# Low-rank matmuls padded to 128 rows, and four moves in TensorE's order

### What does this kernel compute?

```python
xn = _layernorm(x)
# attention
q = _rope((hidden_states @ Wq).reshape(B, S, 32, 128).transpose(0, 2, 1, 3))
blocks = kv_cache[block_table]
...
scores = jnp.einsum('bhsd,bhtd->bhst', q, K) / jnp.sqrt(jnp.float32(HEAD_DIM))
attn = jax.nn.softmax(scores, axis=-1)
ctx = jnp.einsum('bhst,bhtd->bhsd', attn, V)
return ctx.transpose(0, 2, 1, 3).reshape(B, S, H) @ Wo
...
# linear layer, x = xn as 8192 x 4096
out = jnp.einsum('bsd,od->bso', hidden_states, W) + b
probs = jax.nn.softmax(x @ gate_w.T + gate_b, axis=-1)
routing_weights, selected = jax.lax.top_k(probs, 1)
routing_weights = routing_weights / jnp.sum(routing_weights, axis=-1, keepdims=True)
lora_outputs = jnp.stack([x @ A[:r, :].T @ B[:, :r].T for r in (8, 16, 32, 64)], axis=1)
...
x = x + attention + out + selected low-rank output
```

### Which lines change?

The low-rank operands `u_m` and `btc` grow from 64 to 128 partitions, whose upper half is set to zero once at the start. The first projection's slab is loaded in four quarters, each with a semaphore; 16 of its matmuls go between the transposes of row blocks 6 and 7, and the key transposes move 16 matmuls back. The second chunk of keys is put into `p_ctx` instead of `p_sc`, and VectorE copies it out. FILL_FIRST starts its projections with the second tile. In the last head the threshold transpose goes from tile 50 to 55, the spread from 61 to 62, and VectorE's parts likewise. In the output stage, six blocks of piece 0 and three of piece 1 come ahead of the last head's row sums.

```diff
-FILL_FIRST = [0] * 8 + [1] * 8 + [2] * 32 + [1] * 16
+FILL_FIRST = [0, 1, 2, 2] + [1] * 12 + [2] * 23 + [1] * 25
...
-    u_m = sb("u_m", [64, R], BF16)
+    u_m = sb("u_m", [128, R], BF16)
-    btc = [sb(f"btc{i}", [64, 512], BF16) for i in range(2)]
+    btc = [sb(f"btc{i}", [128, 512], BF16) for i in range(2)]
...
-    p_key = [p_sc[c][:, :].bitcast(BF16) for c in range(2)]
+    p_key = [p_sc[1][:, :].bitcast(BF16), p_ctx[:, :].bitcast(BF16)]
...
-            if u == 0:
-                t.wait_ge(s_wq[jq % 2], 16 * (jq // 2 + 1))
+            if jq == 0:
+                if half == 0 and dc % 8 == 0:
+                    t.wait_ge(s_q0[dc // 8], 16)
+            elif u == 0:
+                t.wait_ge(s_wq[jq % 2], 16 * ((jq + 1) // 2))
...
-        for u in range(32):
+        for r in range(7):
+            transpose_rows(r)
+        t.wait_ge(s_e0, 8)
+        t.wait_ge(s_e1, 8)
+        for u in range(16):
+            project(0, u)
+        transpose_rows(7)
+        for u in range(16, 32):
             project(0, u)
         t.wait_ge(s_e0, 16)
         t.wait_ge(s_e1, 16)
+        for u in range(32, 48):
+            project(0, u)
         transpose_first_keys(0)
-        for u in range(32, 64):
+        for u in range(48, 64):
             project(0, u)
         transpose_first_keys(1)
...
-                if j == 31 and tt == 50:
+                if j == 31 and tt == 55:
                     threshold_transpose()
-                if j == 31 and tt == 61:
+                if j == 31 and tt == 62:
                     threshold_spread()
...
-        for k in range(64):
+        order = [(0, range(6)), (1, range(6)), (0, range(6, 8)), (1, range(6, 8))]
+        order += [(k, range(8)) for k in range(2, 64)]
+        for k, rows in order:
...
             if k == 4:
                 t.wait_ge(s_cl, 48)
+                t.wait_ge(s_zr, 3)
...
-            for pos in range(8):
+            for pos in rows:
+                if k == 1 and pos == 3:
+                    spread_sums(31)
...
                     elif pos == 6:
-                        spread_sums(31)
                         t.wait_ge(s_ex, DEN[31] + 1)
...
+        v.memset(u_m[64:128, :], 0.0).then_inc(s_zr, 1)
+        for b in btc:
+            v.memset(b[64:128, :], 0.0).then_inc(s_zr, 1)
...
-                    if g == 13:
+                    if g == 14:
                         threshold_rows()
-                    if g == 15:
-                        mask_ranks()
...
+                if j == 31 and g == 15:
+                    mask_ranks()
...
-        slab(0)
+        for i in range(4):
+            a, b = i * 1024, (i + 1) * 1024
+            g.dma_start(out=wq_t[0][:, a:b], in_=wq_h.ap()[0:128, a:b]).then_inc(s_q0[i], 16)
         gather_k(0, 0)
         gather_k(0, 1)
+        slab(1)
         gather_v(0, 0)
-        slab(1)
         gather_v(0, 1)
```

More of the change, by code:

```diff
@@ L85, in build @@
     s_wq = [sem(f"s_wq{i}") for i in range(2)]
+    s_q0 = [sem(f"s_q0{i}") for i in range(4)]
     s_pq, s_rp, s_qr = sem("s_pq"), sem("s_rp"), sem("s_qr")
@@ L89, in build @@
     s_kt = [sem(f"s_kt{i}") for i in range(4)]
-    s_tp, s_kp, s_kc = sem("s_tp"), sem("s_kp"), sem("s_kc")
+    s_tp, s_kp, s_kc, s_kd = sem("s_tp"), sem("s_kp"), sem("s_kc"), sem("s_kd")
     s_sc, s_ex, s_cx, s_ev = sem("s_sc"), sem("s_ex"), sem("s_cx"), sem("s_ev")
@@ L100, in build @@
     s_xi = [sem(f"s_xi{i}") for i in range(4)]
-    s_xb, s_oe = sem("s_xb"), sem("s_oe")
+    s_xb, s_oe, s_zr = sem("s_xb"), sem("s_oe"), sem("s_zr")
     s_out = [sem(f"s_out{i}") for i in range(4)]
@@ L189, in build, with transpose_rows @@
     KT_key = KT[:, :].rearrange("p (c t i q) -> p c t q i", c=4, t=8, i=128)
-    p_key = [p_sc[c][:, :].bitcast(BF16) for c in range(2)]
+    p_key = [p_sc[1][:, :].bitcast(BF16), p_ctx[:, :].bitcast(BF16)]
     xT_dst = xnT[:, :].rearrange("p (c s) -> p c s", c=DC)
     def tensor_program(t):
-        t.wait_ge(s_idb, 16)
-        t.wait_ge(s_ms, 2)
-        for r in range(8):
+        def transpose_rows(r):
             t.wait_ge(s_n, r + 1)
@@ L229, in transpose_first_keys @@
             tr.then_inc(s_kp, 1)
-        for u in range(32):
+        t.wait_ge(s_idb, 16)
+        t.wait_ge(s_ms, 2)
+        for r in range(7):
[6 more added lines that the diff above has]
+        for u in range(16, 32):
             project(0, u)
@@ L243, in scores @@
                 t.wait_ge(s_qr, 2 * j + 2)
-            if j == 0 and tt in (0, 1, 16):
-                t.wait_ge(s_kc, 2 if tt == 0 else 4)
+            if j == 0 and tt == 0:
+                t.wait_ge(s_kc, 2)
+            elif j == 0 and tt == 16:
+                t.wait_ge(s_kd, 2)
             elif j % 4 == 0 and tt % 16 == 0:
@@ L258, in context @@
                 t.wait_ge(s_ev, 2 * j)
+            elif tc == 0:
+                t.wait_ge(s_kd, 2)
             if j % 4 == 0 and tc % 16 == 0:
@@ L411, in split_mid @@
             s.copy(a_mid, accm[:, :])._wait_ge(s_r1, j + 1).then_inc(s_hi, 1)
[L413 to L418, removed]
+        for half in range(2):
+            s.copy(KT_key[:, 0, 4 * half:4 * half + 4],
+                   p_key[0][:, half * 1024:(half + 1) * 1024
+                            ].rearrange("p (t q i) -> p t q i", t=4, q=2)
+                   )._wait_ge(s_kp, 1).then_inc(s_kc, 1)
         s.wait_ge(s_qr, 2)
@@ L483, in take_gates @@
                             ALU.add)._wait_ge(s_pq, 65 + half)
-            v.tensor_copy(u_m[:, a:b], pq[64:128, :]).then_inc(s_um, 1)
+            v.tensor_copy(u_m[0:64, a:b], pq[64:128, :]).then_inc(s_um, 1)
         def thresholds():
@@ L518, in mask_ranks @@
                 v.wait_ge(s_um, 3 + 2 * half)
-                v.tensor_mul(u_m[:, a:b], u_m[:, a:b], mask[:, :]).then_inc(s_um, 1)
+                v.tensor_mul(u_m[0:64, a:b], u_m[0:64, a:b], mask[:, :]).then_inc(s_um, 1)
         def transpose_k(h, c):
@@ L529, in vector_program @@
             rotate(0, half)
+        for half in range(2):
+            v.tensor_copy(KT_key[:, 1, 4 * half:4 * half + 4],
+                          p_key[1][:, half * 1024:(half + 1) * 1024
+                                   ].rearrange("p (t q i) -> p t q i", t=4, q=2)
+                          )._wait_ge(s_kp, 2).then_inc(s_kd, 1)
         def accumulate(j, g):
@@ L685, in gpsimd_program @@
                     g.wait_ge(s_po, 8 * (oc - 1))
-                g.dma_start(out=btc[oc % 2][:, :],
+                g.dma_start(out=btc[oc % 2][0:64, :],
                             in_=bm_h.ap()[:, oc * 512:(oc + 1) * 512]).then_inc(s_b2[oc % 2], 16)
```

### Where does the old version spend its time?

One profiled execution on the slowest core, in us unless ns is written; L12 is line 12 of the kernel. 1 busy time (PEld: TensorE's weight loads), 2 busy tenths in 40 slices (PEclk: granted clock), 3 DMA queues, 4 the chain that ended last, 5 costly groups with the idle time before them and its releaser, 6 DMA issues.

```text
span 3283.9 us, 37114 instructions; the slowest of 8 cores (3278.3 to 3283.9 us)
## 1 busy us (share of the span) xinstructions
PE 3223.4 (98%) x14961; PEld 1451.0 (44%) x14961; DVE 2203.1 (67%) x1652; ACT 2228.1 (68%) x2293; POOL 164.0 (5%) x173
## 2 busy tenths in 40 slices
PE   4999999999999999999999999999899999999999
PEld 3444444444444444444444444444344444444444
DVE  6688989998998999899999989998701100110111
ACT  6799999999999999999999999999700000000000
POOL 0100100000010010001001000000000000000000
PEclk9999999999999999999999999999999999999999
DMA  9500421330142033015104202400465545654651
GB/s 258 90 17 17 74 44 24 49 62 17 26 73 44 17 50 60 17 36 84 23 17 67 43 17 46 68 17 17 95 160 128 124 88 121 130 121 78 133 131 52
DMA packets 182307, 224.30 MB, mean 68 GB/s; under 512 B 136688, under 2 KB 137336, under 8 KB 167288
## 3 DMA queue, kind: packets, MB, share of 16 engines
q0 software_dynamic: 23824, 135.80, 24.1%
q1 hardware_dynamic: 158312, 86.14, 10.0%
HBM read 316.78 MB, written 25.17 MB: 104 GB/s over the span
## 4 chain that ended last, share of the span: by engine, by line
PE 95%; DVE 2%; ACT 1%; SPq 1%; DMA 1%; issue 1%; DVEq 0%
PE p_q L217 14%; PE p_sc L358 13%; PE p_sc L249 13%; PE p_sc L252 13%; PE p_ctx L262 13%; PE p_ctx L264 13%; PE p_ctx L358 7%; PE p_q L358 7%; DVE acc L534 1%; SPq L716 1%; DVE st L451 0%; DMA xr<-x 0%; ACT xnf L382 0%; PE p_sc L273 0%; PE p_sc L277 0%
## 5 line engine op out<-in xcount | busy, mean ns | idle before, releaser
L427 ACT ACTIVATE ex<-p_sc 128x1024 bf16<-128x1024 f32 x2048 | 2025.4, 1024 | 81.6 <-PE p_sc L252 41.2
L534 DVE TENSOR_TENSOR acc<-acc,pair 128x2048 f32<-128x2048 f32 x480 | 1097.0, 2285 | 3.3
L249 PE MATMUL p_sc<-qt,KT 128*128 128x512 bf16 x2048 | 778.7, 380 | 3.8 <-DVE qt L477 2.2
L252 PE MATMUL p_sc<-qt,KT 128*128 128x512 bf16 x2048 | 777.8, 380 | 0.0
L262 PE MATMUL p_ctx<-ex,V 128*128 128x512 bf16 x2048 | 777.0, 379 | 0.3 <-ACT ex L427 0.3
L264 PE MATMUL p_ctx<-ex,V 128*128 128x512 bf16 x2048 | 776.9, 379 | 0.0
L217 PE MATMUL p_q<-xnT,wq_t 128*128 128x512 bf16 x2112 | 735.7, 380 | 0.2 <-DVE t L476 0.2
L570 DVE TENSOR_TENSOR pair<-ex 128x2048 bf16<-128x2048 bf16 x480 | 586.3, 1221 | 200.7 <-ACT ex L427 197.1
L611 DVE TENSOR_TENSOR KT<-p_sc,xin 128x512 f32<-128x512 f32 x32 | 22.1, 692 | 680.3 <-PE p_sc L358 678.8
L249 PEld LDWEIGHTS p_sc<-qt,KT 128*128 128x128 bf16 x2048 | 200.3, 98 | 280.7 <-ACT ex L427 38.8
L217 PEld LDWEIGHTS p_q<-xnT,wq_t 128*128 128x128 bf16 x2112 | 206.9, 98 | 250.0 <-issue 2.0
(11 more groups left out here) (111 smaller groups left out, 1900.7 us busy)
## 6 DMA issues: line engine op xcount, KB each, us to landing
wq_t<-wq POOLq DMA_DIRECT2D x33, 1024.0 KB, 10.1
xr<-x SPq DMA_DIRECT2D x16, 1024.0 KB, 10.3
xin<-x SPq DMA_DIRECT2D x64, 256.0 KB, 10.2
out<-KT SPq DMA_DIRECT2D x64, 256.0 KB, 9.5
KT<-ktr SPq DMA_DIRECT2D x480, 32.0 KB
wq_t<-wf POOLq DMA_DIRECT2D x13, 1024.0 KB, 8.5
V<-wo POOLq DMA_DIRECT2D x13, 1024.0 KB, 8.0
wq_t<-wo POOLq DMA_DIRECT2D x13, 1024.0 KB, 8.8
```

Source lines behind the costliest of these rows:

```text
L249: m0 = t.matmul(p_sc[i % 2][:, 0:512], kt, q[:, 0:512], start=True, stop=True)
L252: t.matmul(p_sc[i % 2][:, 512:1024], kt, q[:, 512:1024], start=True, stop=True).then_inc(s_sc, 1)
L427: s.activation(ex[:, e:e + R], p_sc[i % 2][:, :], AF.Exp, scale=ISQ)._wait_ge(s_sc, i + 1).then_inc(s_ex, 1)
L534: v.tensor_add(acc[:, :], acc[:, :], pair[g % 3][:, :])._wait_ge(s_pr, 8 + 16 * j + g + 1).then_inc(s_ac, 1)
```

### What were the times without the change?

| what | value |
|---|---|
| time, median of 3 runs | 3285.45 us |
| the profiled execution's own time | 3285.64 us |
| its span (slowest core; all cores 3278.3 to 3283.9) | 3283.9 us |
| TensorE (PE) busy | 3223.4 us, 98% |
| ScalarE (ACT), VectorE (DVE) busy | 2228.1 us (68%), 2203.1 us (67%) |
| granted TensorE clock, 80 to 100 us | 0.91 |
| granted TensorE clock, 2370 to 2380 us | 0.83 |
| starts of consecutive matmuls after the wait for the thresholds | 2345.04, 2345.47, 2345.89, 2346.32 us |
| starts of the first and the ninth score matmul | 90.91, 95.12 us |
| copy of the first weight slab (1024 KB): issue, time to landing | 59.86 us, 10.1 us |
| third reload of `ctx` (2560 KB): issue, time to landing | 2397.83 us, 15.8 us |

### What was expected?

The prediction took TensorE, busy for 98% of the span where the change acts, to set the end. Five terms of 13.7, 6, 6.5, 3 and 2.5 us sum to 31.7 us less: 3254 us, range 3245 to 3266.

### Faster or slower?

New time over old: 0.9937, so faster.

| | kernel before | changed kernel |
|---|---|---|
| time, median of 20 runs | 3311.68 us | 3288.61 us |
| lowest | 3283.95 us | 3261.54 us |
| six lowest runs | 3283.95 to 3286.88 us | 3261.54 to 3263.75 us |

The ratio is 0.9937, with a 95% interval of 0.9908 to 0.9966: the change makes the kernel faster, by about 0.6 to 0.7%. Between the six lowest runs of each kernel lie 22.6 us by their medians (3284.9 and 3262.3 us). The forecast was 31.7 us less and a time of 3254 us, with 3266 us as its upper end.

The account below looks back on a forecast made before the run.

Parts of the forecast that it names:

- the fifth term: First tiles of head 0: eight score matmuls take 4.2 us where 1.7 would do; projections in the gaps save 2.5 us.
- The low-rank matmuls: Output stage: padded to 128 rows, 64 low-rank matmuls each lose an excess of 0.21 us, 13.7 us in all.
- The gates: Last head: threshold transpose issued five tiles later finds its input ready, saving a 3.6 us wait and slow matmuls, 6 us.
- The last row sums: Output stage: 24 matmuls ahead of the sums and the following 24 cover waits of 2.9 and 2.2 us; 6.5 us saved.
- The start: Before row block 7: sixteen projections fill TensorE's idle 3.47 us; 3 us taken, since the slab may be late.
- The worry: At the start: the slab landed only 10.1 us after its issue, so its second quarter may hold up row 7.
- The third reload of `ctx`: Output stage: landed 11 us ahead of first use; the change eats about 8 of them, so nothing was booked.
- The sum: Whole kernel: the five terms add up to 31.7 us saved, giving 3254 us, 1% faster.
- What the forecast said on the clock: After the threshold wait in the last head: the next twelve or so matmuls run at the lower clock, about 2.5 us more.

### Why was the prediction wrong?

The forecast was faster by 31.7 us, at 3254 us with a range of 3245 to 3266. The direction and four of its five terms held. The time did not. The change brought 22.6 us by the lowest runs, 9 us less than forecast, and the step that failed is the fifth term, the first tiles: it was booked as a gain of 2.5 us and came out as a loss of 6.7. The median of 20 runs, 3288.61 us, is above the range for another reason: the forecast started from 3285.45 us, and the same kernel has a median of 3311.68 us over 20 runs. The six lowest runs, with 3262.3 us, lie inside the range.

The main cause of the gain is shown. Padding the 64 low-rank matmuls to 128 rows takes 13.3 us off the output stage, in the changed kernel and with the padding alone, where the kernel took 3273.73 us against 3286.2. The moves in the last head and behind it take 10.8 us off their stages; alone they brought the kernel to 3274.49 us against 3287.21.

The main cause of the shortfall is shown too. In head 0 TensorE waits 5.6 us for the rotation of head 1's queries and then runs slowly, and head 0 takes 82.5 us instead of 75.8. With the rotation two groups earlier it took 74.1 us, and the kernel 3255.94 us. With the new fill list alone, head 0 took 81.9 us and the kernel before became slower, by a ratio of 1.0021 (1.0009 to 1.0032).

Point by point:

- The low-rank matmuls, 13.7 us forecast from a step of 2.16 us that should be 1.94 (64 times the 0.21 us it names is 13.4): measured 13.3. The step is 1.94 us now.
- The gates, 6 us for a wait of 3.6 and slow matmuls behind it: measured 5.3. The threshold transpose found its input ready five tiles later.
- The last row sums, 6.5 us for waits of 2.9 and 2.2 and six slow matmuls: measured 5.5 by the median core. The sums now start at full speed.
- The start, 3 us, held down by a slab that might be late: measured 3.9, with the first score matmul at 85.7 us by the median instead of 89.6. The worry was real: waits for a quarter of the slab ran from nothing to 1.8 us from core to core, and the first score matmul came between 83.2 and 88.0 us. The term's size is the least certain, as the start was not changed alone: in three more runs of kernels that have it the median lay between 85.2 and 87.1 us.
- The first tiles. This is the step that failed: "The gaps now hold projections: 2.5 us." The gain of filling them is there, 1.7 us (head 0 takes 74.1 us instead of 75.8 once the wait is gone). But projections placed earlier also come to their end earlier. The old list has placed 64 projections (the whole of head 1) after tile 43, the new one after tile 39, and the next one needs a buffer that VectorE empties at group 9, behind the exponentials of tile 39. Both lists place 88 projections in head 0; the forecast booked the filled gaps and put nothing for the wait at the place where the count passes 64. That wait costs 8.4 us with the slow matmuls behind it (82.5 against 74.1 us), so the term was -2.5 in the forecast and +6.7 in the run.
- The third reload of `ctx`, of whose 11 us of lead the forecast let the change eat about 8: it was still issued at 2380.12 us on core 7, landed within 17.4 us, and was first used at 2409.6 us. The lead is 12 us: the store of `ctx` ahead of it (`ctxspill`) moved forward together with the matmuls, so that the change ate nothing of the lead.
- The sum. The 31.7 us of forecast terms came out as 13.3 + 5.3 + 5.5 + 3.9 + 1.7 = 29.7 us, less 8.4 for the wait: 21.3 us. The core medians, 3279.8 and 3256.9 us, differ by 22.9. Of the 1.6 us left over, 0.9 lie between head 0 and the last head (2117.0 against 2116.1 us), where nothing was changed and the cores of the kernel before differ by 3 us among themselves; the rest is not accounted for.

What the forecast said on the clock held. The 3.6 us of waiting ahead of the threshold transpose were followed by 13 matmuls about 0.42 us apart, the lower of the two levels (1.2 GHz), and without the wait the stretch from 2330 to 2360 us has a granted clock of 1.00 instead of 0.89. The same price came back with the new wait: 0.83 from 130 to 150 us on core 7. The Trainium skill, page "TensorE: Matmul & The Clock Gate", section "What's actually happening", describes a gate that sets the clock by how busy the engine has been; the trace agrees, with 0.42 us a matmul behind the waits of 3.6 and 5.6 us and 0.216 before them. Not every wait had this price: behind the 2.2 us for `recip` in the kernel before, matmuls started 0.22 us apart.

What the 64 rows cost shows in the weight loads, first in the kernel before and then in the changed one:

```profile
2424.65 0.09 PEld L354 LDWEIGHTS p_sc<-btc,u_m 64*128 64x128 bf16 x1 [0.42 <-issue]
```

```profile
2409.37 0.10 PEld L377 LDWEIGHTS p_sc<-btc,u_m 128*128 128x128 bf16 x1
```

The load of 64 rows starts together with its matmul (2424.65 us for both), and the padded one 0.21 us ahead of it (2409.58 us for the matmul). All 64 loads of either kind on core 7 do the same. The Trainium skill, page "TensorE: Matmul & The Clock Gate", says in "Step-by-step: what each phase is for" that weight loads are pulled ahead of running matmuls if the row groups don't conflict or the load goes to the background buffer. The padded loads agree with that; the 64-row ones are not pulled ahead, and why is not shown.

### What carries over to other kernels?

A list that strews work into gaps has two ends. When a fill is moved forward, find the place where its running sum crosses into the next buffer, and move the release of this buffer ahead of it. Here one number in VectorE's program, 9 to 7, took 8.4 us off head 0 and 5.7 us off the median core. An operand of 64 rows among ones of 128 rows cost a second slot of TensorE here (0.43 us instead of 0.216), and where there is room in the memory, zero rows are cheaper than that.

### What did the runs show of the hardware?

A core can run for a long stretch between the two clock levels. Windows of the changed kernel, core 2 and then core 7 (columns: stretch, length, busy times of PE, PEld, DVE, ACT, POOL with counts, granted clock, DMA share, GB/s):

```profile
150.00:290.00 140.00, 140.00 (x534) 57.97 (x533) 104.22 (x73) 113.01 (x115) 0.57 (x1) 0.81 0.05 10
```

```profile
130.00:150.00 20.00, 14.41 (x56) 5.80 (x55) 10.89 (x9) 10.74 (x11) 4.07 (x3) 0.83 0.64 115
150.00:290.00 140.00, 140.00 (x648) 62.96 (x647) 125.24 (x86) 134.15 (x138) 1.13 (x2) 1.00 0.09 19
```

From 150 to 290 us core 2 is as busy as core 7 and starts 534 matmuls where core 7 starts 648, at a granted clock of 0.81. Core 3 had the same, and from 300 to 400 us core 2 was back at 0.98. Core 7 had the same wait ahead of this stretch and went on at 1.00, so the wait alone doesn't bring it. Its cause stays open, and no trace shows it for the kernel before.
The forecast had nothing on how even the price of the 64 rows is: the stage from the first low-rank matmul to the last matmul took 855.7 us on all eight cores with 64 rows, and a median of 842.4 us in all five traces of kernels with the padding.
